# A perceiver layer on one core: the row factors of the mixer's group norm and of the third norm are applied after the products, and the group projections are added one by one

## The diff under test

ScalarE's squares now wait for y, which VectorE makes without the root (`gate` alone multiplies bank 6). Each projection is a product of its own, in bank 7 (the last in bank 3), and VectorE adds it to the residual with the root as the row's factor: one such addition at the end of each step from step 4 on, and two after the loop. A projection waits until the one before it has been added. The third norm subtracts the mean alone; its root multiplies the result of the linear part in the last operation. Six fill matmuls instead of ten stand in front of the last transposes.

```diff
+        def mixer_bank(g):
+            return bank[3] if g == MG - 1 else bank[7]
-        CLOCK_FILL = (14, 16, 10)
+        CLOCK_FILL = (14, 16, 6)
...
                 if 2 <= t < MG + 2:
                     g = t - 2
-                    act.wait_ge(y_ok, g + 1)
+                    act.wait_ge(yn_ok, g + 1)
                     nc.scalar.activation(sq[:, :], bank[6][:, :], ACT.Square, accum_out=g_ms[:, g:g + 1])\
                         .then_inc(g_ms_ok, 1)
...
+            def output_added(g):
+                dve.wait_ge(op_done, g + 1)
+                dve.wait_ge(g_rs_ok, g + 1)
+                if g:
+                    dve.wait_ge(out_added, g)
+                nc.vector.scalar_tensor_tensor(out=res[:, :], in0=mixer_bank(g)[:, :], scalar=g_rs[:, g:g + 1],
+                                               in1=res[:, :], op0=ALU.mult, op1=ALU.add).then_inc(out_added, 1)
...
-                    dve.wait_ge(g_rs_ok, g + 1)
                     dve.wait_ge(gatew_ok, g + 1)
                     if g >= 2:
                         dve.wait_ge(y_tp, g - 1)
-                    nc.vector.scalar_tensor_tensor(out=y[g % 2][:, :], in0=bank[6][:, :], scalar=g_rs[:, g:g + 1],
-                                                   in1=gate[:, g * GW:(g + 1) * GW], op0=ALU.mult, op1=ALU.mult)\
+                    dve.wait_ge(y_ok, g + 1)
+                    nc.vector.tensor_tensor(y[g % 2][:, :], bank[6][:, :], gate[:, g * GW:(g + 1) * GW], ALU.mult)\
                         .then_inc(yn_ok, 1)
-            dve.wait_ge(op_done, MG)
-            nc.vector.tensor_tensor(res[:, :], res[:, :], bank[7][:, :], ALU.add).then_inc(res_final, 1)
-            dve.wait_ge(res_final, 1)
-            layernorm(3)
+                if t >= 4:
+                    output_added(t - 4)
+            output_added(MG - 2)
+            output_added(MG - 1)
+            dve.wait_ge(out_added, MG)
+            link(nc.vector.bn_stats(stats[:, :], res[:, :]))
+            link(nc.vector.bn_aggr(mv[:, :], stats[:, :]))
+            nc.vector.tensor_scalar(xn[:, :], res[:, :], mv[:, 0:1], None, ALU.subtract).then_inc(ln_out, 1)
+            nc.vector.tensor_scalar(mv[:, 1:2], mv[:, 1:2], LN_EPS, None, ALU.add).then_inc(ln_var, 1)
...
-            nc.vector.tensor_tensor(fin[:, :], bank[2][:, :], res[:, :], ALU.add).then_inc(fin_ok, 1)
+            dve.wait_ge(ln_rs, 3)
+            nc.vector.scalar_tensor_tensor(out=fin[:, :], in0=bank[2][:, :], scalar=rstd[:, 0:1], in1=res[:, :],
+                                           op0=ALU.mult, op1=ALU.add).then_inc(fin_ok, 1)
...
             def out_products(g, chunks):
                 w = big("out", g)
                 pe.wait_ge(yt_ok, g + 1)
+                if g and chunks[0] == 0:
+                    pe.wait_ge(out_added, g - 1 if g == MG - 1 else g)
                 for k in chunks:
-                    last = nc.tensor.matmul(bank[7][:, :], yt[g % 2][:, k, :], w[:, k, :],
-                                            start=g == 0 and k == 0, stop=g == MG - 1 and k == TPB - 1)
+                    last = nc.tensor.matmul(mixer_bank(g)[:, :], yt[g % 2][:, k, :], w[:, k, :], start=k == 0, stop=k == TPB - 1)
...
                     if g >= 1:
-                        pe.wait_ge(yn_ok, g)
+                        pe.wait_ge(g_ms_ok, g)
...
-            pe.wait_ge(res_final, 1)
+            pe.wait_ge(out_added, MG)
             keep_clock(CLOCK_FILL[2])
```

More of the change, by code:

```diff
@@ L273, in perceiver_program @@
         op_done = sem("op_done")
-        res_final = sem("res_final")
+        out_added = sem("out_added")
         la_done = sem("la_done")
```

## What the kernel has to compute

```
yg  = y.reshape(B, L, 8, 512)                       # 8 groups of 512 columns
var = mean(yg * yg, axis=-1, keepdims=True)
yn  = (yg * rsqrt(var + 1e-5)).reshape(B, L, 4096) * norm_weight * silu(gate)
x   = x + einsum('bli,di->bld', yn, out_proj_w)     # 4096 -> 512
...
h   = layernorm(x)                                  # (x - mean) / sqrt(var + 1e-5)
x   = x + h @ weight.T + bias + adapter(h)          # adapter: rank 16, chosen by row of a table
```

## Where the time went without the edit

| | us |
|---|---|
| median of 3 runs | 691.02 (689.29 to 691.3) |
| the profiled execution's own time | 691.03 |
| its span in the profile | 688.4 |
| TensorE busy | 665.9 (97%) |
| VectorE busy | 445.3 (65%) |
| ScalarE busy | 411.7 (60%) |
| GpSimd busy | 317.6 (46%) |
| TensorE busy from 603.3 to 643.3 us (steps 4 to 6) | 40.0 of 40.0 |
| TensorE busy from 657 to 675 us | 16.82 of 18.00 |
| TensorE busy from 675 to 688.4 us | 8.76 of 13.4 |
| granted clock, 556 to 675 us; 675 to 688.4 us | 1.00; 0.97 |

### Profiler output for the unedited kernel

One profiled execution on the slowest core, in us unless ns is written; L12 is line 12 of the kernel. 1 busy time (PEld: TensorE's weight loads), 2 busy tenths in 40 slices (PEclk: granted clock), 3 DMA queues, 4 the chain that ended last, 5 costly groups with the idle time before them and its releaser, 6 DMA issues.

```text
span 688.4 us, 13614 instructions
## 1 busy us (share of the span) xinstructions
PE 665.9 (97%) x4326; PEld 577.3 (84%) x4326; DVE 445.3 (65%) x955; ACT 411.7 (60%) x1174; POOL 317.6 (46%) x462
## 2 busy tenths in 40 slices
PE   7989999999999999999999999999989899999997
PEld 7878997899799879988997899799967798888853
DVE  5875658465856666575758565946586589755632
ACT  5658555755664575557554755574467288877630
POOL 3863644265244606270635164335202067987430
PEclk9999999999999999999999999999999999999999
DMA  9401201020102100210111020101190476566100
GB/s 297 149 19 62 93 1 62 0 91 0 61 0 91 38 23 0 91 61 0 43 48 61 0 91 0 61 1 63 71 417 2 150 255 251 229 215 254 83 0 15
DMA packets 13950, 59.40 MB, mean 86 GB/s; under 512 B 2096, under 2 KB 6576, under 8 KB 8032
## 3 DMA queue, kind: packets, MB, share of 16 engines
q1 hardware_dynamic: 13920, 59.01, 23.3%
HBM read 58.75 MB, written 0.26 MB: 86 GB/s over the span
## 4 chain that ended last, share of the span: by engine, by line
PE 86%; DVE 7%; ACT 4%; issue 1%; POOL 1%; DMA 1%; SPq 0%; DVEq 0%; POOLq 0%; ACTq 0%
PE bank L1096 22%; PE bank L1098 21%; PE bank L1097 21%; PE bank L1204 8%; PE bank L1280 4%; PE bank L1322 3%; DVE cacc L1013 2%; PE bank L1141 2%; PE bank L1385 2%; ACT probs L651 1%; ACT cacc L714 1%; DMA probs<-in_ctx_t 1%; DVE res L963 1%; DVE seg_hi L1025 1%; DVE part_max L892 1%
## 5 line engine op out<-in xcount | busy, mean ns | idle before, releaser
L797 DVE TENSOR_TENSOR pt_lo<-bank,pt_hi 128x512 fp32r<-128x512 f32 x128 | 88.2, 690 | 111.5 <-ACT pt_hi L574 111.1
L1096 PE MATMUL bank<-wkv_hi,kv_hi 128*128 128x256 f32 x544 | 154.6, 284 | 2.7 <-DVE kv_lo L797 2.7
L1098 PE MATMUL bank<-wkv_hi,kv_lo 128*128 128x256 f32 x544 | 153.6, 282 | 0.0
L1097 PE MATMUL bank<-wkv_lo,kv_hi 128*128 128x256 f32 x544 | 153.3, 282 | 0.0
L574 ACT ACTIVATE pt_hi<-bank 128x512 fp32r<-128x512 f32 x128 | 76.9, 603 | 119.1 <-PE bank L1204 119.1
L470 POOL TENSOR_TENSOR k_rs<-k_ms,rms_eps 128x1 f32<-128x1 f32 x136 | 34.3, 252 | 231.3 <-ACT junk L580 231.3
L651 ACT ACTIVATE probs<-bank,neg_max 128x512 f32<-128x512 f32 (+1 forms) x160 | 97.2, 653 | 42.1 <-DVE neg_max L902 42.1
L1096 PEld LDWEIGHTS bank<-wkv_hi,kv_hi 128*128 128x128 f32 x544 | 103.0, 189 | 9.5 <-issue 2.8
L1097 PEld LDWEIGHTS bank<-wkv_lo,kv_hi 128*128 128x128 f32 x544 | 103.1, 190 | 4.6
L1098 PEld LDWEIGHTS bank<-wkv_hi,kv_lo 128*128 128x128 f32 x544 | 103.4, 190 | 0.0
L892 DVE TENSOR_REDUCE part_max<-bank 128x1 f32<-128x512 f32 x128 | 83.0, 686 | 2.4 <-PE bank L1098 2.3
(11 more groups left out here) (178 smaller groups left out, 1396.8 us busy)
## 6 DMA issues: line engine op xcount, KB each, us to landing
w_in<-in_w_xbc SPq DMA_DIRECT2D x12, 1024.0 KB, 6.9
wx_raw<-in_wq SPq DMA_DIRECT2D x8, 1024.0 KB, 4.8
wx_raw<-in_wo SPq DMA_DIRECT2D x8, 1024.0 KB, 4.8
w_in<-in_w_gate SPq DMA_DIRECT2D x8, 1024.0 KB, 5.1
w_in<-in_w_out SPq DMA_DIRECT2D x8, 1024.0 KB, 4.9
wkv_raw<-in_wkv SPq DMA_DIRECT2D x8, 512.0 KB, 5.2
probs<-in_ctx_t SPq DMA_DIRECT2D x8, 512.0 KB, 9.0
gate<-in_norm_w SPq DMA_DIRECT2D x1, 2048.0 KB, 7.8
```

The source lines that it names most:

```text
L797: nc.vector.tensor_tensor(dst, src, hi, ALU.subtract).then_inc(done, 1)
L1096: nc.tensor.matmul(dst, a_hi, b_hi, start=start, stop=False)
L1097: nc.tensor.matmul(dst, a_hi, b_lo, start=False, stop=False)
L1098: return nc.tensor.matmul(dst, a_lo, b_hi, start=False, stop=stop)
```

## Measured

The kernel now needs 5.3% more time.

| | before | after |
|---|---|---|
| median | 690.6 us (6 runs, 689.29 to 691.3) | 727.06 us (6 runs, 724.91 to 729.38) |
| ratio | | 1.0529 (95%: 1.0503 to 1.0556) |
| span in the profile | 688.4 us | 725.8 us |

The change makes the kernel 36.5 us slower. The loss was forecast, at about half its size.

The account below looks back on a forecast made before the run. TensorE bounds the mixer from step 4; after the change it and VectorE take turns. Terms +12.9, 3.7, +2.2, +1.4, -0.9 and -0.2 were given as +19.3 us together, forecasting 710.2 us, range 705.5 to 717.

Parts of the forecast that it names:

- The wait: Steps 4 to 6: projection waits for the previous projection's addition, VectorE's last operation; 4.3 us more per step, +12.9 us.
- the rest: Waits from step 7 on: about 3.7 us net in step 7, +2.2 in step 8, +1.4 for step 9 and last two projections.
- takes 3.5 us: Mixer steps from step 4: the projection, once started behind the wait, takes 3.5 us; the next conv block waits behind it.
- The root out of the chain: Mixer: the change removes the root, 1.67 us in front of y, from the chain.
- the alternative: VectorE finishes each addition before TensorE wants it; only root waits of steps 7 to 9 and end go: 5.7 us, 685.3; faster 0.03.
- The early step: First y in the mixer comes earlier by the root; worth only -0.2 us, as TensorE was busy then.
- The end: Last normalization loses the root and four of ten fill matmuls: -0.9 us.

Follow-up runs that it names:

- addition ahead of bank 6: The changed kernel with each addition moved between the gate and the addition into bank 6; 712.51 us, 1.0295 times the kernel before.

## Afterwards

### Why the prediction was right in its direction and too low in its size

**The main cause.** The change puts a new hand-off into every step. A projection waits for the addition of the one before it, and VectorE, in order, gets to that addition only behind its bank 6 addition and y. TensorE, which had run without a gap in steps 4 to 7, now idles 4.4 to 4.5 us in each of them and 2.4 us in steps 8 and 9, and it runs most of the projection behind each wait at its lower clock. From the conv block of step 4 to the last addition the kernel takes 107.8 us instead of 71.7: of these 36.1 us the slower projections are 13.8 and the waits the other 22.3. The same instructions with the additions at the beginning of VectorE's step took 691.39 us, the same as the kernel before (ratio 0.9998, 95% interval 0.9976 to 1.0021), against 727.06 us. So the place of the addition makes the whole loss.

**The wait: right, and 2 us short.** The prediction had the projection start 14.1 to 14.2 us after the conv block and TensorE idle 4.3 us in steps 4 to 6 (+12.9 us), and 7.3 us more for the rest: 20.2 us of waits. The projection started 14.4 to 14.6 us after the conv block, with 4.4 to 4.5 us idle, and all the waits together cost 22.3 us. With TensorE kept busy by fill matmuls while it waited, the clock stayed full, a step lasted 17.8 us where 17.7 had been forecast, and the kernel took 712.75 us, 21.4 us above the one without the waits.

**The failed step: "takes 3.5 us".** The sum took the projection's time at full clock and left the clock to the range ("its granted clock may fall"), whose upper end, 717 us, did not hold it either. Up to the next product, the projections of steps 4 to 6 took 6.1 to 6.3 us instead of 3.5, that of step 7 5.7, that of step 8 5.15, and the three of four products of the next one 4.3 instead of 2.6: 13.8 us in all. The granted clock was 0.81 in the idle 4.3 us of step 7, 0.54 in the projection behind it and 1.00 after that. The fill matmuls brought 14.3 us back. This term is most of the distance from 710.2 to the measured 727.06 us: 710.2 + 13.8 = 724.0. The Trainium skill, "TensorE: Matmul & The Clock Gate", section "What's actually happening", says that the default state is the throttled one and that activity releases it, with 1.2 and 2.4 GHz as its two states; by that rule, the trace agrees: the same eight records took 6.29 us behind an idle stretch and 3.70 us behind fill matmuls.

**The addition of the terms.** The terms of the sum, 12.9, 3.7, 2.2, 1.4, -0.9 and -0.2 us, add up to 19.1 and not to 19.3 us; from 691.02 us that gives 710.1. In the traces the difference is 37.4 us: 22.3 for the waits (20.2 forecast), 13.8 for the clock (nothing), 0.8 in step 3 (-0.2), -0.7 at the end (-0.9), and 1.25 before the mixer, for which there was no term. One of the wait terms does not come out of its own rows either: in step 7 the projection starts 4.5 us later, and TensorE's wait for y that this replaces was 0.36 us, so the net is 4.1 us and not 3.7.

**The root out of the chain: priced too high in the alternative.** The prediction put up to 5.7 us on the root's leaving steps 7 to 9 and on the shorter end, if no addition made TensorE wait. With the additions at the beginning of the step that case was built, and it gained nothing that can be told from noise (691.39 us beside 692.21). The 1.67 us before y were VectorE's wait. TensorE waited for y 0.9 us in the whole stretch, because it had projections to run meanwhile, and it got 1.9 us of new waits for ScalarE's copy of the transposed y instead. The net price of 3.7 us for step 7 did take this overlap into account; the alternative did not.

**The early step: a sign wrong, small.** The first y, earlier by the root, was to bring 0.2 us. Instead, step 3 lost 0.8 us. ScalarE squares bank 6 only after y now: in step 2 its square starts 1.51 us after the bank 6 addition does, instead of 0.72. So its high parts of the gate weights and the conv taps behind them come 0.8 us later too; the copy that the first projection needs ended late, and TensorE idled 1.15 us for it. The projection behind that wait ran at a clock of 1.00. The Trainium skill, "PSUM — Partial Sum Buffer", section "PSUM bank collisions raise a hardware error", says that two engines may not access one bank in the same partitions at the same time, two reads included; it bears on why the square stands behind y. No run here tried the two together.

**The end: right in sign.** 0.9 us were forecast for the third norm without its root and with six fill matmuls, 0.72 us came.

**What is left.** About 1.25 us of the difference between the two profiled executions lie before the mixer, in code that is the same. No run looked into it, and the cause stays open.

### What to carry to other kernels

When a result is handed from TensorE to an engine that is already behind it and TensorE must have it back in the same step, the two engines take turns; look for the place in the other engine's order where it idles (here the 3.5 to 4.4 us before the conv taps), as the same addition cost 36 us at the end of the step and nothing at its beginning. If a wait of some microseconds in TensorE is forecast, put the price of the clock into the sum and not into the range: here 2.3 to 2.8 us for each wait of 4.4 us, more than half of the wait itself. And a wait on the engine that is not the bottleneck is worth only what the bottleneck's own rows say it waits.

### What the runs showed of the hardware that was not expected

The clock fell after shorter idle stretches too, and stayed down for most of the projection behind them. Idle stretches of TensorE and the projection behind them, as the timeline has it, where 3.65 to 3.70 us is full clock:

| kernel | idle, us | projection, us |
|---|---|---|
| after, step 3 | 1.15 | 3.67 |
| after, step 8 | 2.37 | 5.31 |
| addition ahead of bank 6, step 4 | 3.10 | 5.28 |
| addition ahead of bank 6, step 5 | 2.94 | 6.47 |
| addition ahead of bank 6, step 6 | 2.93 | 5.37 |
| addition ahead of bank 6, step 7 | 2.93 | 6.52 |
| after, step 7 | 4.37 | 6.27 |
| fill matmuls, step 7 | 0.20 | 3.70 |

The length of the wait does not set the price by itself: 2.93 us of idle time cost 1.7 us in one step (clock 0.67 over the projection) and 2.9 us in the next (0.55).

In step 7 of the kernel after, the clock was low for about 5.2 us of the 5.7 us from the start of the projection ((1 - 0.54) / 0.5 x 5.7, an estimate from the two levels), so the projection took 1.7 times as long as before. At the end of the kernel, TensorE's gaps of 0.7 to 0.8 us between its last products cost no clock, with ten fill matmuls or with six: it reads 1.00 from 678 to 685 us in the kernel before and 1.00 from 679.5 to 685.6 us in the one with early additions. The lower figure over the last stretch comes from the 3.4 us behind TensorE's last product (0.87 and 0.95).
